# Scores in three pairs of PSUM banks, one bank for the weighted sum, one for TensorE's pieces

## The diff under test

The eight PSUM banks are one tensor. Six of them form three pairs, which the halves of the scores take in turn; one bank holds the weighted sum, one the pieces (the first batch keeps its old bank for them). A half of the scores waits for the exponential three halves back. The weighted sum of a group waits for VectorE's transpose of the group before. In the pieces' bank each piece waits until the one before it was read, and for that the pieces move: the bounds from unit 7 to 8, the projection from 5 and 6 to 6 and 7, V from 8 and 9 to 9 and 10, the row maxima from 10 to 11. VectorE takes `pv_out(b, 1)` ahead of `bound`, `combine(b, 0)` ahead of `v_out`, and `pv_out(b, 2)` ahead of `ln1`. Left out below are the other reads and writes of `m_ps`, changed in the same manner, and the branch for large scores, which now takes turns in one bank.

```diff
+PAIRS = 3
...
-        s_ps = ps("s_ps", [P, HG, L])
-        pv_ps = ps("pv_ps", [P, 2, L])
-        m_ps = ps("m_ps", [P, 2, L])
+        acc = ps("acc", [P, 8, L])
+        s_ps, pv_ps, m_ps = acc[:, 0:4, :], acc[:, 4:6, :], acc[:, 6:8, :]
+
+        pairs = [acc[:, 2 * i:2 * i + 2, :] for i in range(PAIRS)]
+        pv_bank, m_bank = acc[:, 6, :], acc[:, 7, :]
...
+        def piece_bank(b):
+
+            return m_ps[:, 0, :] if first(b) else m_bank
...
                         act.wait_ge(s["st_done"], 2 * g + half + 1)
                         nc.scalar.activation(probs[u % 4][:, 2 * half:2 * half + 2, :],
-                                             s_ps[:, 2 * half:2 * half + 2, :], ACT.Exp).then_inc(s["exp_done"], 1)
+                                             pairs[(2 * g + half) % PAIRS], ACT.Exp).then_inc(s["exp_done"], 1)
...
-                nc.vector.transpose(pv_sb[:, hg % 2, :], pv_ps[:, hg % 2, :]).then_inc(s["pv_ready"], 1)
+                nc.vector.transpose(pv_sb[:, hg % 2, :], pv_bank).then_inc(s["pv_ready"], 1)
...
                 pv_out(b, 0)
                 if hn:
-                    k_split(nx, m_ps[:, 0, :])
+                    k_split(nx, m_bank)
                 if first(b):
                     shift_gates()
                 if hp:
                     residual1(pv)
+                pv_out(b, 1)
                 if hn:
                     bound(nx)
-                pv_out(b, 1)
                 if hp:
                     ln2_apply(pv)
+                combine(b, 0)
                 if hn:
                     v_out(nx)
                     row_maxima(nx)
-                combine(b, 0)
+                pv_out(b, 2)
                 if b.n + 2 < B:
                     ln1(b.plus(2))
-                pv_out(b, 2)
                 if hp:
-                    h2_t_out(pv, 0)
+                    h2_t_out(pv)
...
             def x_t(b):
                 pe.wait_ge(s["xhat_ready"], 4 * (b.n + 1))
+                if b.n >= 1:
+                    pe.wait_ge(s["v_ready"], b.n)
                 if b.n >= 3:
-                    pe.wait_ge(s["lg_ready"], b.n - 2)
-                transposes(0, lambda t: xhat[:, t, :], "xt_done")
+                    pe.wait_ge(s["lt_ready"], b.n - 2)
+                transposes(piece_bank(b), lambda t: xhat[:, t, :], "xt_done")
...
             def v_proj(b, part=None):
-                if b.at_least(2) and part != 1:
-                    pe.wait_ge(s["x1_ready"], b.n - 1)
+                if b.at_least(1) and part != 1:
+                    pe.wait_ge(s["bound_read"], b.n + 1)
                 for i in halves(part):
                     for t in (2 * i, 2 * i + 1):
-                        ins = by_columns(m_ps[:, 1, t * D:(t + 1) * D], h_t[:, t * P:(t + 1) * P], wv_sb[:, :])
+                        ins = by_columns(m_bank[:, t * D:(t + 1) * D], h_t[:, t * P:(t + 1) * P], wv_sb[:, :])
...
             def bounds(b):
                 pe.wait_ge(s["sq_ready"], 2 * (b.n + 1))
                 pe.wait_ge(s["k_split"], SPLIT * b.n + 2)
-                mm(m_ps[0:32, 0, :], head[:, :], q_sq[:, :], start=True, stop=True)
-                mm(m_ps[32:64, 0, :], head[:, :], k_sq[:, :], start=True, stop=True).then_inc(s["bound_done"], 1)
+                if b.at_least(2):
+                    pe.wait_ge(s["x1_ready"], b.n - 1)
+                mm(piece_bank(b)[0:32, :], head[:, :], q_sq[:, :], start=True, stop=True)
+                mm(piece_bank(b)[32:64, :], head[:, :], k_sq[:, :], start=True, stop=True).then_inc(s["bound_done"], 1)
...
-                if b.at_least(1) or u >= 1:
-                    pe.wait_ge(s["exp_done"], 2 * g - 1 + half)
+                pair = 2 * g + half
+                if pair >= PAIRS:
+                    pe.wait_ge(s["exp_done"], pair - PAIRS + 1)
                 for side in range(SIDES):
                     hp = hg * (HG // SIDES) + half
-                    ins = mm(s_ps[:, SIDES * half + side, :], side_rows(k_aug[b.par], side, hp, slice(kt * P, (kt + 1) * P)),
+                    ins = mm(pairs[pair % PAIRS][:, side, :], side_rows(k_aug[b.par], side, hp, slice(kt * P, (kt + 1) * P)),
...
-                if kt == 0 and (b.at_least(1) or hg >= 2):
-                    pe.wait_ge(s["pv_ready"], NG * b.n + hg - 1)
+                if kt == 0 and (b.at_least(1) or hg >= 1):
+                    pe.wait_ge(s["pv_ready"], NG * b.n + hg)
                 pe.wait_ge(s["exp_done"], 2 * g + 2)
                 for j in range(HG):
-                    ins = mm(pv_ps[32 * j:32 * j + VC, hg % 2, :], v_aug[b.par][:, kt, hg * HG + j, :], probs[u % 4][:, j, :],
+                    ins = mm(pv_bank[32 * j:32 * j + VC, :], v_aug[b.par][:, kt, hg * HG + j, :], probs[u % 4][:, j, :],
...
+                if i == 0:
+                    if b.n < B - 2:
+                        pe.wait_ge(s["k_split"], SPLIT * (b.n + 2) + 2)
+                    elif not last(b):
+                        pe.wait_ge(s["lt_ready"], b.n)
                 if i == 0 or last(b):
                     pe.wait_ge(s["attn_t_ready"], b.n + 1 + i if last(b) else b.n + 1)
                 for j, t in enumerate(range(T)[half_tiles(i)]):
-                    y = y_half[i][:, j * D:(j + 1) * D] if last(b) else m_ps[:, 1, t * D:(t + 1) * D]
+                    y = y_half[i][:, j * D:(j + 1) * D] if last(b) else m_bank[:, t * D:(t + 1) * D]
...
             def h2_tr(b):
                 pe.wait_ge(s["h2_ready"], b.n + 1)
-                transposes(0, lambda t: h2e[b.par][:, t, 0:D], "h2t_done")
+                if b.n < B - 2:
+                    pe.wait_ge(s["v_ready"], b.n + 3)
+                else:
+                    pe.wait_ge(s["x1_ready"], b.n + 1)
+                transposes(m_bank, lambda t: h2e[b.par][:, t, 0:D], "h2t_done")
...
-                    if hn and u == 7:
-                        bounds(nx)
                     if u > 0:
                         weigh(b, u - 1)
                     elif hp:
@@ -1529,15 +1551,15 @@
                         q_proj(nx, u - 1)
                     if hn and u in (3, 4):
                         k_proj(nx, u - 3)
-                    if hp and u in (5, 6):
-                        project(pv, u - 5)
-                    if hn and u in (8, 9):
-                        v_proj(nx, u - 8)
-                    if hn and u == 10:
+                    if hp and u in (6, 7):
+                        project(pv, u - 6)
+                    if hn and u == 8:
+                        bounds(nx)
+                    if hn and u in (9, 10):
+                        v_proj(nx, u - 9)
+                    if hn and u == 11:
                         row_maxima(nx)
                     if hp and u == 12:
-                        if hn:
-                            pe.wait_ge(s["bound_read"], nx.n + 1)
                         h2_tr(pv)
                     if hp and u == 13:
                         route(pv)
```

More of the change, by code:

```diff
@@ L771, in modulate1 @@
                     dve.wait_ge(s["v_done"], 2 * b.n)
-                nc.vector.tensor_scalar(h_t[:, :], m_ps[:, 0, :], ca_t[:, pick(b.n)], sa_t[:, pick(b.n)],
+                nc.vector.tensor_scalar(h_t[:, :], piece_bank(b), ca_t[:, pick(b.n)], sa_t[:, pick(b.n)],
                                         ALU.mult, ALU.add).then_inc(s["ht_ready"], 1)
@@ L778, in q_out @@
                     dve.wait_ge(s["q_split"], 4 * b.n)
-                nc.vector.tensor_scalar(qf[:, :], m_ps[:, 0, :], cols[:, 0:1], QSCALE, ALU.add, ALU.mult
+                nc.vector.tensor_scalar(qf[:, :], piece_bank(b), cols[:, 0:1], QSCALE, ALU.add, ALU.mult
                                         ).then_inc(s["qf_ready"], 1)
@@ L825, in v_out @@
                 nc.vector.tensor_tensor(v_aug[b.par][:, :, :, 0:DK],
-                                        m_ps[:, 1, :].rearrange("p (t h c) -> p t h c", t=T, c=DK),
+                                        m_bank.rearrange("p (t h c) -> p t h c", t=T, c=DK),
                                         bv_b[:, :].rearrange("p (a h c) -> p a h c", a=1, c=DK).to_broadcast([P, T, H, DK]),
@@ L832, in bound @@
                 dve.wait_ge(s["bound_done"], b.n + 1)
-                nc.vector.reduce_max(bmax[:, :], m_ps[0:64, 0, :], AX).then_inc(s["bound_read"], 1)
+                nc.vector.reduce_max(bmax[:, :], piece_bank(b)[0:64, :], AX).then_inc(s["bound_read"], 1)
                 dve.wait_ge(s["bound_read"], b.n + 1)
@@ L857, in row_maxima @@
                             dve.wait_ge(s["mx_written"], base_ + T * h + t + 1)
-                            nc.vector.reduce_max(row_max[:, t, bass.ds(h, 1)], m_ps[:, t % 2, :], AX
+                            nc.vector.reduce_max(row_max[:, t, bass.ds(h, 1)], m_bank, AX
                                                  ).then_inc(s["mx_read"], 1)
                     for i in range(2):
-                        dve.wait_ge(s["mx_written"], base_ + H * T + i + 1)
+                        dve.wait_ge(s["mx_written"], base_ + H * T + 2)
```

(25 more changed lines are left out.)

## What the kernel has to compute

```python
def attention(x, Wq, bq, Wk, bk, Wv, bv, Wo, bo):      # H = 16, dk = 8
    Q, K, V = heads(x @ Wq.T + bq), heads(x @ Wk.T + bk), heads(x @ Wv.T + bv)
    probs = softmax(einsum('bhqd,bhkd->bhqk', Q, K) / sqrt(dk))
    intervened = probs.at[:, :, :, 0].set(0.0)
    intervened = intervened / clip(intervened.sum(-1, keepdims=True), 1e-9)
    combined = probs + 0.5 * (intervened - probs)
    return merge(einsum('bhqk,bhkd->bhqd', combined, V)) @ Wo.T + bo

h = layernorm(x) * (1 + ca) + sa
x = x + ga * attention(h)
h = layernorm(x) * (1 + cb) + sb
x = x + gb * expert_ffn(h)     # router softmax, top k rows for each expert, gelu MLP, scatter-add
```

## Baseline

| what | value |
|---|---|
| time, median of 3 runs | 475.72 us (473.43 to 475.76) |
| the profiled execution | 473.43 us, span 471.6 us |
| busy, whole span | PE 357.3 us (76%), ACT 293.0 (62%), DVE 285.0 (60%), POOL 187.6 (40%) |
| ACT busy in 120 to 150 us / 180 to 210 us | 27.83 / 27.82 of 30.00 us |
| PE busy in the same stretches | 28.67 / 28.78 of 30.00 us |
| DVE busy in the same stretches | 20.53 / 20.51 of 30.00 us |
| granted TensorE clock, 60 to 270 us | 1.00 |
| exponentials of the scores | the last ends at 290.78 us |

### Its profile

The page is one execution under the profiler, slowest core; times in us unless marked ns, Lnnn a source line. Parts: engine busy times, 40 slices in busy tenths (PEclk is TensorE's granted clock), DMA queues, the critical chain, the costliest instruction groups (busy, mean ns, idle before and its releaser), DMA issues.

```text
span 471.6 us, 8461 instructions
## 1 busy us (share of the span) xinstructions
PE 357.3 (76%) x2953; PEld 131.8 (28%) x2953; DVE 285.0 (60%) x831; ACT 293.0 (62%) x336; POOL 187.6 (40%) x186
## 2 busy tenths in 40 slices
PE   3977999999999999999999997300028999287750
PEld 2321223223233232232232121100016555043330
DVE  5749847757577578578485355699985755041100
ACT  5467999999999999999999996000004434122220
POOL 6207405424225126044043030200017688887764
PEclk9989999999999999999999999555556999788895
DMA  5400705125033043060060101040003456454422
GB/s 138 134 6 4 178 1 156 29 64 139 27 107 111 13 127 101 2 179 26 32 174 3 47 24 46 25 135 1 0 0 90 128 92 142 61 100 96 64 22 22
DMA packets 40720, 33.57 MB, mean 71 GB/s; under 512 B 4420, under 2 KB 38500, under 8 KB 40676
## 3 DMA queue, kind: packets, MB, share of 16 engines
q1 hardware_dynamic: 33812, 26.29, 19.7%
q0 software_dynamic: 6144, 6.43, 8.6%
q10 hardware_dynamic: 720, 0.27, 0.2%
HBM read 11.70 MB, written 8.52 MB: 43 GB/s over the span
## 4 chain that ended last, share of the span: by engine, by line
PE 34%; ACT 23%; issue 15%; DVE 12%; POOL 10%; DMA 4%; POOLq 1%; DVEq 0%; ACTq 0%
ACT probs L474 22%; PE pv_ps L1450 11%; POOL out L711 8%; PE s_ps L1436 7%; PE m_ps L1345 4%; DVE qk_aug L1158 4%; DMA out<-qk_aug,idx_out 2%; PE pv_ps L1628 2%; POOL qk_aug L697 2%; PE m_ps L1350 2%; PE s_ps L1607 2%; PE s_ps L1620 1%; PE m_ps L1584 1%; PE pv_ps L1486 1%; DMA qk_aug<-h_rows,idx_in 1%
## 5 line engine op out<-in xcount | busy, mean ns | idle before, releaser
L474 ACT ACTIVATE probs<-s_ps 128x1024 f32<-128x1024 f32 x256 | 245.0, 1025 | 22.0 <-PE s_ps L1436 21.1
L1450 PE MATMUL pv_ps<-probs,v_aug 128*32 128x512 f32 x1024 | 139.6, 612 | 0.1
L1436 PE MATMUL s_ps<-qk_aug 64*128 64x512 bf16 x512 | 93.1, 387 | 16.9 <-ACT probs L474 10.2
L697 POOL DMA_INDIRECT qk_aug<-h_rows,idx_in x32 | 34.6, 1080 | 64.1 <-issue 59.7
L711 POOL DMA_INDIRECT out<-qk_aug,idx_out x32 | 52.7, 1648 | 14.4 <-issue 9.1
L1436 PEld LDWEIGHTS s_ps<-qk_aug 64*128 64x128 bf16 x512 | 24.0, 93 | 108.7 <-ACT probs L474 77.3
L880 DVE STREAM_TRANSPOSE pv_sb<-pv_ps 128x512 f32<-128x512 f32 x32 | 22.9, 714 | 47.8 <-PE pv_ps L1450 47.8
L593 POOL CAST q_part<-qf 128x512 bf16<-128x512 f32 x7 | 4.3, 609 | 87.5 <-DVE qf L779 87.5
L521 ACT ACTIVATE qk_aug<-m_ps 128x256 f32<-128x256 f32 x1 | 0.4, 384 | 53.2 <-PE m_ps L1613 53.2
L1450 PEld LDWEIGHTS pv_ps<-probs,v_aug 128*32 128x32 f32 x1024 | 21.0, 108 | 32.8 <-issue 24.3
L1628 PE MATMUL pv_ps<-probs,qk_aug 128*128 128x512 f32 x56 | 30.0, 686 | 0.0
(11 more groups left out here) (199 smaller groups left out, 527.1 us busy)
## 6 DMA issues: line engine op xcount, KB each, us to landing
qk_aug<-q_part SPq DMA_DIRECT2D x48, 128.0 KB, 2.5
qk_aug<-k_part SPq DMA_DIRECT2D x48, 128.0 KB, 2.5
h_rows<-h2e SPq DMA_DIRECT2D x8, 528.0 KB, 3.0
qk_aug<-in_w SPq DMA_DIRECT2D x16, 256.0 KB, 3.4
x_in_sb<-in_x SPq DMA_DIRECT2D x8, 256.0 KB, 3.2
out<-x SPq DMA_DIRECT2D x8, 256.0 KB, 2.5
qk_aug<-h_rows,idx_in POOLq DMA_INDIRECT x32, 2.8
out<-qk_aug,idx_out POOLq DMA_INDIRECT x32, 3.4
```

The source lines that it names most:

```text
L474: nc.scalar.activation(probs[u % 4][:, 2 * half:2 * half + 2, :], s_ps[:, 2 * half:2 * half + 2, :], ACT.Exp).then_inc(s["exp_done"], 1)
L697: nc.gpsimd.indirect_dma_start(rows[q][:, c, :], None, h2_dram[:, :], bass.IndirectOffsetOnAxis(ap=idx_in[q][:, c:c + 1], axis=0)).then_in ...
L1436: ins = mm(s_ps[:, SIDES * half + side, :], side_rows(k_aug[b.par], side, hp, slice(kt * P, (kt + 1) * P)), side_rows(q_aug[b.par], side, ...
L1450: ins = mm(pv_ps[32 * j:32 * j + VC, hg % 2, :], v_aug[b.par][:, kt, hg * HG + j, :], probs[u % 4][:, j, :], start=kt == 0, stop=kt == T - ...
```

## On the chip

The changed kernel takes 460.49 us, the median of four runs (458.60 to 461.63), where the kernel before took 474.58 us beside it (472.10 to 475.76). The profiled executions took 473.43 us before and 461.63 us after (spans 471.6 and 459.8 us), so what the two profiles can account for is 11.8 us; the rest is the spread between executions.

A forecast was written before the change was run, and what follows sets the result against it. The prediction took ScalarE and TensorE to bound the kernel together in attention. From 475.7 us, 6.5 us less in the later batches and 2.5 us more in the first gave about 471.7 us, range 464 to 478.

The forecast's parts named there:

- That idle time is all that deeper buffering can win: Attention, ScalarE: only the 22.0 us idle before the exponentials can be won; 0.96 us each makes 30.6 us a batch.
- Half of the idle time of the later batches goes: Seven later batches, ScalarE: about half of 2.0 us idle time each goes, -6 to -7 us.
- TensorE's costs for a unit, 1.98 us with a piece and 1.54 without, leave little room: Attention batch: TensorE needs about 30 us, just under ScalarE's 30.6 us.
- The group boundaries: Four per batch: TensorE waits there for VectorE's transpose of the weighted sum, now in a single bank.
- the two larger estimates: Second group's transpose behind the residual's statistics, router's read behind the layer norm: some 0.7 us each.
- the small one for every boundary: TensorE's wait for a transpose at each of four group boundaries: an estimated 0.2 us each.
- The first batch, +2 to +3 us: Gates' arithmetic keeps VectorE until 41.64 us, so TensorE waits for the bank; partly replaces later stalls, +2 to +3 us.
- The strongest way to the other side: VectorE late at every group boundary beyond the lead: each batch loses 0.5 us more, the first 4; about 483 us.

## Review

### Why the prediction missed the size

**The main cause of the gain is the lead of one more exponential.** With three pairs of banks a half of the scores waits for the exponential three halves back and not two. With that one wait drawn in again and everything else of the change kept, the kernel took 481.3 us where the changed kernel takes 460.5 and the kernel before 473.3 to 474.6. So the lead brings some 21 us. Without it the rest of the change, which makes room for the third pair, costs 8 us: the moved pieces and VectorE's new order bring no gain of their own. Of the 8 us, one bank for the weighted sum makes 1.6 (474.9 us with it alone in the kernel before), and by subtraction the rest lies with the single bank for the pieces and what goes with it. But the lead needs the new order: with VectorE's old order in the changed kernel the time was 480.9 us.

The kernel was to become 4 us faster and became 14.1 us faster. The two profiled executions differ by 11.8 us, so the terms below account for 7.8 of the missing 10 us; the rest is the spread between executions.

**"That idle time is all that deeper buffering can win", with 0.96 us for an exponential: this step failed, and with it some 6 us.** The prediction let the lead win back idle time of ScalarE and nothing else. 0.96 was 245.0 us of busy time over 256. It was taken as ScalarE's floor, 30.6 us a batch. But one exponential overlaps the next when that is ready, and a wait shorter than the overlap shows as busy time, not as idle time. In the changed kernel 38 exponentials in one piece took 35.34 us, and one by itself takes 1.02, so back to back they come every 0.93 us ((35.34 - 1.02) / 37). The Trainium skill, ScalarE: Activation LUTs, section What ACT_TABLE_LOAD costs, gives 186 ns + 0.833 ns for each element for an ACTIVATE with immediate scale and bias, and says that back-to-back ones overlap by about 93 ns; an estimate by that page is 1.04 us alone and 0.95 us in a row. The runs show 1.02 and 0.93, an overlap of 0.09 us, as the page has it. The busy time fell by 6.1 us when the lead came (245.0 to 238.9), and rose by 6.8 us when the lead alone was taken away (245.7), with the three pairs still taken in turn. The sign was to be had from the trace of the kernel before, which has one long run without a stop, eleven exponentials in 10.33 us, 0.93 us each ((10.33 - 1.02) / 10):

```profile
261.48 10.33 ACT L474 ACTIVATE probs<-s_ps 128x1024 f32<-128x1024 f32 x11
```

With the lead a batch is no longer ScalarE's to set. It takes 31.09 us, of which TensorE works 29.95 us and waits for VectorE twice for 0.57 us, and ScalarE, busy for 29.91 us, stops where TensorE is late.

**Half of the idle time of the later batches goes: held.** It was 2.18 us in a batch and is 1.18. The sum of 6 to 7 us for it agrees with the fall of ScalarE's idle time before the exponentials in the whole kernel, 22.0 to 15.0 us.

**TensorE's costs for a unit, 1.98 us with a piece and 1.54 without, leave little room: held.** The changed kernel shows 1.97 and 1.53. In the first 19 exponentials of a batch the lead takes up the difference from ScalarE's 1.86 to 1.87 us, with no idle time at all.

**The group boundaries: the two larger estimates held, the small one for every boundary did not.** The second group's transpose behind the residual's statistics, and the router's read behind the layer norm, were put at 0.7 us each, and ScalarE stops for 0.55 and 0.58 us at them. The 0.2 us that each of the four boundaries was to cost do not show: TensorE's matmuls wait for a transpose once in a batch of the changed kernel, and with the single bank alone in the kernel before a batch stayed at 32.92 us. TensorE's order has other work between the last matmul of one group and the first of the next, and VectorE's transpose fits into it.

**The first batch, +2 to +3 us: this step failed, some 3 us of the miss.** The gates' arithmetic does hold the first transpose of the weighted sum, and ScalarE stops for 4.85 us. But the first batch is no longer than before. The prediction let the stall replace a part of the later stops there; it replaces all of them. From its first exponential on ScalarE stood still for 5.8 us in the first batch (4.85 and 0.90), and for 5.6 us in the kernel before (1.68, 0.27, 2.74 and 0.94). There the bounds' matmuls stood in TensorE's program at a place where they waited 1.9 us for VectorE's splitting of k, which comes behind the same arithmetic. And the lead was given no gain in the first batch. From the first exponential to the 33rd, with which the second batch starts, the kernel before took 36.0 us, 38.7 with the single bank for the weighted sum alone, the changed kernel 38.0 with the lead taken away, and 36.0 as it is. So the cost of 2 to 3 us is there without the lead, and the lead makes up for it. With half of the gates' arithmetic moved behind the first transpose the kernel took 460.7 us, no less: ScalarE ran the 32 exponentials without a stop, but the transfers that stack the second batch's q and k started 3.55 us later, behind a load that needs the gates, and the second batch's scores waited 3.96 us for them.

The terms, predicted and measured: later batches -6.5 and -12.0 us (12.7 less the 0.7 of the first batch), first batch +2.5 and -0.7 by the transpose of its last group (+0.1 by the 33rd exponential, and then -12.8 for the later ones), after the last exponential 0 and +0.9, whose cause stays open. The strongest way to the other side that was named, VectorE late at each boundary by more than the lead and a time of about 483 us, comes near what the kernel does with VectorE's old order, 480.9 us. There TensorE waits at two of four boundaries, 2.02 and 1.00 us, and in four batches its clock falls behind the longer wait.

### What to carry to other kernels

The busy time of instructions that overlap is not a floor. Take the rate of the longest unbroken run in the trace; what lies above it is waiting too, and deeper buffering wins it back with the visible idle time. Once a lead lets the engine that fills the buffers run without waiting, look at that engine: here TensorE has no slack left, and a wait of 0.57 us for VectorE passes on whole, although the lead is longer (0.93 us). So count, for each handoff that is now single, how much of the other engine's program stands ahead of it. And before a new stall is charged, subtract the stops that the old program has in the same stretch.

### What had not been expected of the hardware

After a wait of 4.10 us in the first batch TensorE's eight matmuls of a weighted sum took 1.93 us (41.02 us) instead of 1.06 to 1.07. The granted clock was 1.00 from 30 to 38 us, TensorE stood still from 37 to 41, and from 41 to 46 us the clock was 0.50, the lower level of 1.2 GHz. With VectorE's old order the same followed waits of some 2 us, in four batches of six. So in these places TensorE's stall cost more than its length. The Trainium skill, TensorE: Matmul & The Clock Gate, Part 1, says that the clock is gated by how busy TensorE has been, at half or at full rate; the trace agrees, since the granted clock is 0.50 there and 1.93 us is nearly twice 1.06.

One bank instead of two for an accumulator that is read in 0.7 us after every fourth unit cost nothing in the later batches of the kernel before, 32.92 us against 32.94.
